# An eight-core two-layer attention and router kernel: reordered sums, masks, score inputs and gate projection

## The chip, the cores and the metric

The kernel runs on the eight cores of one Trainium2 chip. Each core has five in-order engines: TensorE (PE), VectorE (DVE), ScalarE (ACT), GpSimd (POOL) and SyncE (SP). The metric is the time of one execution in microseconds (us), that of the slowest core. Lower is better.

## The reference

Input `x` is 4 x 256 tokens x 256 channels. Four steps follow one another, and each adds to `x`:

```python
x = x + attn0(cond(x, f, f, w0, u0, c))   # 16 heads of 16, causal softmax
x = x + ffn0 (cond(x, f, f, w1, u1, c))   # router: top 2 of 8 experts on all tokens, then @ w3.T + b3
x = x + attn1(cond(x, f, f, w2, u2, c))   # 32 heads of 8, decaying linear attention, group norm, silu gate
x = x + ffn1 (cond(x, f, f, w3, u3, c))   # clip, round to fp8, one matrix
# cond(r, k, v): ek = exp(min(k, 30)); nf, df / nb, db = forward / backward scans
#   a = a * decay + ek*v, b = b * decay + ek, decay = exp(-exp(w)) * (0.5 + 0.5*sigmoid(sum(c)))
#   num = nf + nb - ek*v + euk*v;  den = df + db - ek + euk;  euk = exp(min(u + k, 30))
#   out = sigmoid(r) * num / max(den, 1e-8) * (0.8 + 0.2*sigmoid(sum(c)))
```

The inputs of the scans (`f`, called fside) do not depend on `x`, so all four pairs of scans can run ahead of the layer that needs them. Everything else is a chain.

## The kernel before, in words

Each core takes one batch and, in the second attention and the last matrix, its own half of the 256 tokens. Activations lie with channels on the 128 partitions, in two blocks (`k` or `kb` = 0, 1) of 128 channels, tokens along the free dimension. There are no hardware loops: each engine has one straight list of instructions, written by hand in the order in which it runs (SP from line 285, POOL 305, ACT 395, PE 557, DVE 894), and semaphores (`wait_ge`, `then_inc`) tie the lists together. An instruction that waits holds all that stands behind it on its engine. `link(...)` is an operation followed by a wait for its own end. A float32 matmul is two instructions in the trace; the eight PSUM banks are `bk(0)` to `bk(7)`.

The stages, with the lines that the change touches:

- **Head.** SP and ACT start the loads (287 to 299, 420 to 422). DVE clips fside (943) and makes the decay (945 to 949) from two exponentials of ACT (426 to 428). The scans (914 to 923) of layer 0 follow, `den` first. PE waits for the tiny load `offset`, reads it into a register (582, 583), runs 13 dummy matmuls (`keep_warm`, 585) and then adds up the scans of layer 0 with identity matmuls (589 to 610). DVE takes these sums (`den_max` 965, `gated` 987, which writes `z0`). `scan` of later layers, the mask products of ACT (`decay_mask`, 413) and sums on POOL (326 to 349) fill the time beside it.
- **First attention.** `project` (613) in four calls (677 to 680), each over both channel blocks; ACT copies the results out head by head (`heads`, 452). `row_scores` (620) adds a causal mask with four identity matmuls (567) and the head products (573). DVE takes row maxima (1010 to 1025) and puts them into `q` (1029). `column_scores` (636) gives the turned scores, ACT exponentiates them (459), PE weights the values (645 to 659) and turns them, DVE divides (1075 to 1082), PE applies `o0` (717).
- **Router and experts.** DVE makes `z1` (1092). PE applies `o0` a second time to banks 2 and 3 (`again`, 727) as the start of the next residual sum, makes the router products (737), the logit sum (744), the first part of `w3` (749), the identity matmul of `x` (750), the choice `chosen` (755), the expert matmuls (760, 765) and the last part of `w3` (771). DVE makes the logits, top 2, the block matrices `bd` and the gates (1104 to 1144), the numerator of layer 2 (1120, 1147, 1149), `zF` of block 0 (1157) and `quotient(2)` (1160) and a scan (1162); ACT has the gelu (518) and `zF` of block 1 (523), behind a table load (520).
- **Second attention.** DVE writes `z2` into `zpad` (1171), mixes neighbouring tokens (`mix_own`, `mix_front`, 1166) for k, v and g, and builds the score inputs `rm` (1193) and `rdec` (1196) from the r projection. PE: r (798), k (802), v (823), scores of block 0 (824), k and v by token (826, 828), gate projection g (830), state (836), scores of block 1 (839), then output sums (844, 851), variance (860) and `o1` (876, 881). `decay_scores` (1204) on DVE multiplies scores by the mask `wmask`. ACT copies, takes the gate's sigmoid (539), loads its exponential table (540), and makes reciprocals and norms (542 to 551). POOL adds up layer 3 (380 to 393).
- **Tail.** DVE: norm (1235 to 1245), four small numbers (1246 to 1250), fp8 rounding (1254 to 1275), output (1282).

## Time and profile before

| | us |
|---|---|
| three runs | 87.56, 87.30, 87.24; median 87.30 |
| the profiled execution | 87.48 |
| its span, slowest core (7) | 85.7 (spans of the eight: 84.3 to 85.7) |
| busy in the span: PE, DVE, ACT, POOL | 68.8, 71.7, 49.9, 24.0 |
| DMA | 8.50 MB, nearly all moved before 28 us and from 38 to 50 us |

The span runs from the first to the last instruction of a core; 1.8 us of the execution lie around it. A line of the timeline has start, busy time, engine, line of the kernel, operation, tiles (buffer numbers left out), the count of instructions merged and, in brackets, how long the engine was idle before and who released it. On DVE one instruction's busy time overlaps the next by some 0.07 us, so steps are read from start to start.

### The profile page before, as it was taken

The numbers are of one execution on the slowest core, as the hardware profiler recorded it, in microseconds if no ns is written. First come the engines' busy times: TensorE is split into PE (matmuls) and PEld (weight loads), VectorE is DVE, ScalarE is ACT, GpSimd is POOL, SyncE is SP. The second block draws the span as 40 slices with busy tenths as digits, with TensorE's granted clock in tenths as the row PEclk, the third lists the DMA queues.
The fourth block names the chain that finished last, engine by engine and source line by source line (L and its number), as shares of the span: only waits on it lengthen the run. The fifth ranks groups of instructions, "written<-read, shape, count | busy, mean of one in ns | idle before, by whom it ended". The sixth has DMA issues, their size and how long they took to land.

```text
span 85.6 us, 1648 instructions; the slowest of 8 cores (84.3 to 85.7 us)
## 1 busy us (share of the span) xinstructions
PE 68.8 (80%) x598; PEld 47.8 (56%) x599; DVE 71.7 (84%) x178; ACT 49.9 (58%) x114; POOL 24.0 (28%) x32
## 2 busy tenths in 40 slices
PE   0059998689999879999899997989799978978020
PEld 0023486458575436456767575857697866767010
DVE  0089929999995998999895999998999999976990
ACT  0555107659999996998859907593411183169200
POOL 7100000000079999990030050000028203900000
PEclk9999999999999999999999999999999999999975
DMA  0679899999860000009999900000000000000001
GB/s 11 178 148 161 244 284 325 343 322 313 291 264 22 0 0 0 0 0 161 188 211 214 211 12 0 0 0 0 0 0 0 0 0 8 0 4 0 0 0 61
DMA packets 2457, 8.50 MB, mean 99 GB/s; under 512 B 530, under 2 KB 1298, under 8 KB 1938
## 3 DMA queue, kind: packets, MB, share of 16 engines
q1 hardware_dynamic: 1872, 6.17, 24.7%
q0 software_dynamic: 288, 2.10, 12.7%
q10 hardware_dynamic: 290, 0.14, 0.6%
q8 instruction: 4, 0.07, 0.3%
q14 instruction: 3, 0.02, 0.1%
HBM read 8.27 MB, written 0.13 MB: 98 GB/s over the span
## 4 chain that ended last, share of the span: by engine, by line
PE 42%; DVE 34%; ACT 9%; issue 6%; DMA 3%; ACTq 1%; DVEq 1%
PE bank L580 7%; ACT probs L463 4%; PE bank L573 4%; PE bank L616 4%; DVE zaug L1166 4%; DMA offset<-in_offset 3%; DVE row_max L1022 3%; PE bank L567 3%; PE bank L851 2%; PE bank L720 2%; PE bank L649 2%; PE bank L688 2%; PE bank L737 2%; DVE fwd_odd L922 2%; PE bank L771 2%
## 5 line engine op out<-in xcount | busy, mean ns | idle before, releaser
L413 ACT ACTIVATE wmask<-consts,numbers 128x128 f32<-128x128 f32 x32 | 9.9, 392 | 0.8 <-DVE numbers L993 0.8
L580 PE MATMUL bank<-still 128*128 128x512 bf16 x14 | 6.1, 612 | 5.2 <-DMA offset<-in_offset 5.2
L407 ACT ACT_TABLE_LOAD x6 | 7.7, 1283 | 2.3 <-issue 2.2
L328 POOL TENSOR_TENSOR eu<-eu,fk 128x512 f32<-128x512 f32 x2 | 2.9, 1456 | 21.5 <-DVE bwd_odd L920 21.5
L567 PE MATMUL bank<-consts_bf 128*128 128x512 bf16 x24 | 6.7, 381 | 0.6 <-DVE q_heads L1029 0.4
L580 PEld LDWEIGHTS bank<-still 128*128 128x128 bf16 x15 | 2.0, 139 | 8.3 <-issue 8.2
L922 DVE TENSOR_TENSOR_SCAN fwd_even<-numbers,seq 128x256 f32<-128x256 f32 x8 | 6.4, 821 | 0.0
L463 ACT ACTIVATE probs<-bank 128x1024 f32<-128x1024 f32 x6 | 5.8, 1020 | 0.8 <-PE bank L573 0.8
L922 DVE TENSOR_TENSOR_SCAN fwd_odd<-numbers,seq 128x256 f32<-128x256 f32 (+1 forms) x8 | 5.6, 731 | 0.0
L920 DVE TENSOR_TENSOR_SCAN bwd_even<-seq,numbers 128x255 f32<-128x255 f32 x8 | 5.2, 669 | 0.0
L920 DVE TENSOR_TENSOR_SCAN bwd_odd<-seq,numbers 128x255 f32<-128x255 f32 (+1 forms) x8 | 5.1, 664 | 0.0
L1014 DVE TENSOR_REDUCE row_max<-bank 128x4 f32<-128x1024 f32 x4 | 4.8, 1212 | 0.0
L1211 DVE TENSOR_TENSOR probs<-bank,wmask 128x1024 f32<-128x1024 f32 x4 | 4.7, 1204 | 0.0
L380 POOL TENSOR_TENSOR eu<-eu,fown 128x256 f32<-128x256 f32 x1 | 0.7, 730 | 13.3 <-DVE rest L1193 13.3
L567 PEld LDWEIGHTS bank<-consts_bf 128*128 128x128 bf16 x24 | 2.2, 97 | 3.9 <-DVE q_heads L1029 1.5
L616 PE MATMUL bank<-z,weights 128*128 128x256 f32 x16 | 3.9, 386 | 0.2 <-DVE z L987 0.2
L937 DVE TENSOR_SCALAR numbers<-small 128x8 f32<-128x8 f32 x1 | 0.2, 171 | 4.2 <-DMA small<-in_small 4.2
L1166 DVE SCALAR_TENSOR_TENSOR zaug<-probs,small,k_heads 128x128 f32<-128x128 f32 x8 | 3.5, 489 | 0.0
L616 PEld LDWEIGHTS bank<-z,weights 128*128 128x128 f32 x16 | 2.9, 190 | 1.1 <-DVE z L987 0.6
L573 PE MATMUL bank<-k_heads,q_heads 32*128 32x256 f32 (+1 forms) x64 | 3.5, 342 | 0.0
L573 PE MATMUL bank<-q_heads,k_heads 32*128 32x256 f32 (+1 forms) x64 | 3.5, 342 | 0.0
L440 ACT ACTIVATE rec<-den 128x256 f32<-128x256 f32 x2 | 0.8, 417 | 4.2 <-DVE den L965 4.2
(242 smaller groups left out, 187.9 us busy)
## 6 DMA issues: line engine op xcount, KB each, us to landing
switch<-in_switch SPq DMA_DIRECT2D x1, 2048.0 KB, 15.8
wmask<-in_own POOLq DMA_DIRECT2D x2, 1024.0 KB, 11.3
weights<-in_weights SPq DMA_DIRECT2D x1, 1280.0 KB, 17.5
weights<-in_weights SPq DMA_DIRECT2D x1, 768.0 KB, 7.8
weights<-in_weights SPq DMA_DIRECT2D x1, 512.0 KB, 10.4
consts<-in_consts SPq DMA_DIRECT2D x1, 405.5 KB, 8.4
fk<-in_fside SPq DMA_DIRECT2D x1, 256.0 KB, 3.3
x<-in_x SPq DMA_DIRECT2D x1, 256.0 KB, 3.0
```

Of the source, the lines that this page charges most:

```text
L407: A.add_instruction(mybir.InstLoadActFuncSet(name=nc.get_next_instruction_name(), act_func_set_id=which))
L413: A.activation(wmask[:, h], const("negd"), ACT.Exp, scale=lam[:, h:h + 1]).then_inc(s["wmask"], 1)
L463: A.activation(probs[:, 2 * u + rp], pair(base + 2 * rp)[:].rearrange("p (b n) -> p b n", b=2), ACT.Exp, scale=D0 ** -0.5).then_inc(s["pro ...
L567: mm(four(base + g, n), identb, mask[kind].unsqueeze(1).to_broadcast([P, 512 // n, n]), start=True, stop=False)
L573: last = mm(four(base + g, n)[:, b], left(rows, e, c), right(rows, e, c), start=False, stop=(b == len(blocks) - 1), tile_position=(32 * g, 0))
L580: mm(bk(at), still[:, 0:P], still[:], start=True, stop=True)
L616: last = mm(bk(at)[:, 0:T], mat(name + "0")[:, k, o * P:(o + 1) * P], z0[:, k], start=(k == 0), stop=(k == NB - 1))
L920: return V.tensor_tensor_scan(b, seq[:, m, k, 1:T][:, ::-1], decay.to_broadcast([P, T - 1]), 0.0, ALU.add, ALU.mult)
L922: return V.tensor_tensor_scan(f, decay.to_broadcast([P, T]), seq[:, m, k], 0.0, ALU.mult, ALU.add)
L1014: V.reduce_max(wide_max(kb, rp), pair(base + 2 * rp)[:].rearrange("p (g e t) -> p g e t", g=2, e=2), axis=X).then_inc(s["max_done"], 1)
L1166: return V.scalar_tensor_tensor(dst, dz, col(MAA_COL[name] + k), z, ALU.mult, ALU.add)
L1211: V.tensor_tensor(masked[:, n].rearrange("p r n -> p (r n)"), pair((4, 0)[n % 2])[:], wmask[:, h:h + 8].rearrange("p h t -> p (h t)"), ALU ...
```

## The change

It does the following, from the head to the tail. Head: PE no longer waits for `offset` before its dummy matmuls; the register is read just ahead of the second attention. The clip and its exponential go in halves, the decay takes one DVE step fewer, two small DVE operations go behind the first scans, and the bf16 masks are loaded before the q, k, v weights. First attention: the four mask matmuls of the first scores move into the gaps of the sums of layer 0; `project` goes block by block; `add_u(2)` and its exponential `own_keys(2)` go later. Router: `again` is dropped, ACT copies the sum out (`x1`) and PE adds it back by identity; the numerator of layer 2 is added up on PE (`second_num`, 6 matmuls) where DVE did it; `zF` of block 0 goes to ACT ahead of its table load, that of block 1 to DVE. POOL does two of its products earlier and waits for the first scores before the sums of layer 3. Second attention: `rm` of block 1 is made on ACT, `rdec` in halves, the mixing for g goes behind the second masked product and the g projection behind the second scores. Gate terms: one DVE product and two ACT copies in place of four DVE products. Tail: the four small numbers go before the last norm, and the halving goes to ACT.

```diff
+            sp.dma_start(cbf[:], d["consts_bf16"]).then_inc(s["in_cbf"], 16)
             sp.dma_start(wall[:, 0:3], d["weights"][:, 0:3]).then_inc(s["in_qkv"], 16)
             sp.dma_start(consts[:, P:NCONST], d["consts"][:, P:NCONST]).then_inc(s["in_consts"], 16)
-            sp.dma_start(cbf[:], d["consts_bf16"]).then_inc(s["in_cbf"], 16)
...
-            pool.wait_ge(s["t_full"], NB)
+            pool.wait_ge(s["in_fown"], 16)
+            pool.wait_ge(s["euk3"], 1)
+            G.tensor_tensor(own_eukv[:], own_euk[:], fown[:], ALU.mult).then_inc(s["eukv"], 1)
+            pool.wait_ge(s["rec"], 2)
+            G.tensor_tensor(eu[:, 2, 1], fwds[0][:, 1], rec[:, 2], ALU.mult).then_inc(s["rec_used"], 1)
             G.memset(vm[:].rearrange("p g e c -> p (g e c)"), 0.0).then_inc(s["vm_cleared"], 1)
-            pool.wait_ge(s["rec"], 2)
-            pool.wait_ge(s["lg_full"], 1)
-            G.tensor_tensor(eu[:, 2, 1], fwds[0][:, 1], rec[:, 2], ALU.mult).then_inc(s["rec_used"], 1)
-            pool.wait_ge(s["rm"], 1)
-            pool.wait_ge(s["in_fown"], 16)
-            pool.wait_ge(s["euk"], 4)
-            G.tensor_tensor(own_eukv[:], own_euk[:], fown[:], ALU.mult).then_inc(s["eukv"], 1)
+            pool.wait_ge(s["score_full"], 1)
...
+            A.activation(tf, csum, ACT.Exp, scale=-1.0).then_inc(s["tf"], 1)
+            act.wait_ge(s["params"], 2)
             link(A.activation(dw, cw, ACT.Exp))
-            A.activation(tf, csum, ACT.Exp, scale=-1.0)
             A.activation(dw, dw, ACT.Exp, scale=-1.0).then_inc(s["decays"], 1)
-            act.wait_ge(s["clipped"], 1)
-            A.activation(seq[:, 1], seq[:, 0], ACT.Exp).then_inc(s["ek"], 1)
+            for k in range(NB):
+                act.wait_ge(s["clipped"], k + 1)
+                A.activation(seq[:, 1, k], seq[:, 0, k], ACT.Exp).then_inc(s["ek"], 1)
...
-            own_keys(2)
-            decay_mask(13, 22)
-            act.wait_ge(s["u_added"], 4)
-            A.activation(own_euk[:], own_eukv[:], ACT.Exp).then_inc(s["euk"], 1)
+            decay_mask(13, 23)
+            act.wait_ge(s["u3_added"], 1)
+            A.activation(own_euk[:], own_eukv[:], ACT.Exp).then_inc(s["euk3"], 1)
             act.wait_ge(s["den_max1"], 1)
             reciprocal(rec[:, 1], eu[:, 1, 1])
-            decay_mask(22, 28)
+            decay_mask(23, 30)
             exponentials(0)
-            decay_mask(28, H1)
+            own_keys(2)
+            decay_mask(30, H1)
             exponentials(1)
...
+                A.activation(x1[:, k], bk(SUM_BANK[k])[:, 0:T], ACT.Copy).then_inc(s["x1"], 1)
...
+            act.wait_ge(s["b2s"], 1)
+            act.wait_ge(s["e_full"], 1)
+            A.activation(zF[:, 0], bk(0)[:, 0:T], ACT.Identity, bias=b2s[:]).then_inc(s["experts0"], 1)
             load(SIGMOID_SET)
-            act.wait_ge(s["b2s"], 1)
-            act.wait_ge(s["e_full"], 2)
...
+            act.wait_ge(s["r1_full"], 1)
+            for e in range(GH):
+                last = A.activation(rm[:, 1, e], bk(1)[:, 0:OWN], ACT.Identity, scale=col(QUAD_COL + e), bias=0.0)
+            last.then_inc(s["rm_odd"], 1)
...
+                if kb == 0:
+                    act.wait_ge(s["gate_terms"], 1)
+                    for k in range(NB):
+                        A.activation(gbeta[:, k], gated_g[:, k], ACT.Identity, scale=col(BETA_COL + k),
+                                     bias=0.0).then_inc(s["gbeta"], 1)
...
-            pe.wait_ge(s["in_offset"], 16)
-            own = pe.value_load(offset[0:1, 0:1], min_val=0, max_val=OWN)
             pe.wait_ge(s["still"], 1)
             keep_warm(13)
...
+            pe.wait_ge(s["in_cbf"], 16)
+            masks("wide", 0, later, (3, 2))
...
+            masks("wide", 0, later, (1, 0))
...
-            project("q", 0, 4)
-            project("k", 0, 5)
-            project("q", 1, 6)
-            project("k", 1, 7)
-
-            pe.wait_ge(s["in_cbf"], 16)
+            for k in range(NB):
+                project("q", 0, 4, k)
+                project("k", 0, 6, k)
+            for k in range(NB):
+                project("q", 1, 5, k)
+            for k in range(NB):
+                project("k", 1, 7, k)
...
-            def again(k):
-                for o in range(NB):
-                    mm(bk(2 + o)[:, 0:T], mat("o0")[:, k, o * P:(o + 1) * P], zT[:, k], start=(k == 0), stop=False)
-
-            again(0)
...
-            again(1)
+
+            def second_num(k):
+                dst = bk(NUM_BANK[k])[:, 0:T]
+                mm(dst, ident, eu[:, 2, 0, k], start=True, stop=False)
+                mm(dst, ident, fwds[0][:, 0, k], start=False, stop=False)
+                mm(dst, ident, bwds[0][:, 0, k], start=False, stop=True).then_inc(s["num_sum2"], 1)
+
+            pe.wait_ge(s["eukv"], 3)
+            pe.wait_ge(s["num_scans2"], 1)
+            second_num(0)
             pe.wait_ge(s["lgr"], 1)
             mm(bk(1)[:, 0:E], const("ones"), lgr[:], start=True, stop=True).then_inc(s["logit_full"], 1)
-
-
-            for o in range(NB):
+            second_num(1)
+
+            def third(o):
+                pe.wait_ge(s["x1"], o + 1)
+                mm(bk(SUM_BANK[o])[:, 0:T], ident, x1[:, o], start=True, stop=False)
                 for k in range(NB):
-                    mm(bk(2 + o)[:, 0:T], mat("w3")[:, k, o * P:(o + 1) * P], z1[:, k], start=False, stop=False)
-                mm(bk(2 + o)[:, 0:T], ident, x[:, o], start=False, stop=False)
-                if o == 0:
-                    pe.wait_ge(s["in_expert"], 16)
-                    pe.wait_ge(s["hot"], 1)
-                    pe.wait_ge(s["in_consts"], 16)
-                    mm(bk(1)[:, 64:64 + TOPK * EB], const("place"), hot[:].rearrange("p k c -> p (k c)"), start=True,
-                       stop=True).then_inc(s["chosen_full"], 1)
+                    mm(bk(SUM_BANK[o])[:, 0:T], mat("w3")[:, k, o * P:(o + 1) * P], z1[:, k], start=False, stop=False)
+
+            third(0)
+            pe.wait_ge(s["in_expert"], 16)
+            pe.wait_ge(s["in_consts"], 16)
+            pe.wait_ge(s["hot"], 1)
+            mm(bk(1)[:, 64:64 + TOPK * EB], const("place"), hot[:].rearrange("p k c -> p (k c)"), start=True,
+               stop=True).then_inc(s["chosen_full"], 1)
+            third(1)
...
+                if kb == 1:
+                    pe.wait_ge(s["num2"], NB)
...
+            pe.wait_ge(s["in_offset"], 16)
+            own = pe.value_load(offset[0:1, 0:1], min_val=0, max_val=OWN)
             keep_warm(2, 4)
...
-                pe.wait_ge(s["rm"], kb + 1)
                 if kb == 0:
+                    pe.wait_ge(s["rm"], 1)
                     pe.wait_ge(s["kown"], 1)
                     pe.wait_ge(s["gel"], 4)
-                    pe.wait_ge(s["rdec"], 1)
+                    pe.wait_ge(s["rdec"], NB)
                 else:
+                    pe.wait_ge(s["rm_odd"], 1)
                     pe.wait_ge(s["masked"], 2)
                 for e in range(GH):
...
-            pe.wait_ge(s["mixg"], 1)
-            channels(7, "g1", lambda k: mixg[:, k]).then_inc(s["g_full"], 1)
...
             rwkv_scores(1)
+            pe.wait_ge(s["mixg"], 1)
+            channels(7, "g1", lambda k: mixg[:, k]).then_inc(s["g_full"], 1)
...
-            V.tensor_scalar(seq[:, 0], fk[:], 30.0, None, ALU.min).then_inc(s["clipped"], 1)
-
+            for k in range(NB):
+                V.tensor_scalar(seq[:, 0, k], fk[:, k], 30.0, None, ALU.min).then_inc(s["clipped"], 1)
+
+            dve.wait_ge(s["tf"], 1)
+            link(V.tensor_scalar(tf, tf, 2.0, 2.0, ALU.mult, ALU.add))
+            half_c = step(V.reciprocal(csum, tf))
             dve.wait_ge(s["decays"], 1)
-            link(V.tensor_scalar(tf, tf, 1.0, None, ALU.add))
-            link(V.reciprocal(csum, tf))
-            link(V.tensor_scalar(dfac, csum, 0.5, 0.5, ALU.mult, ALU.add))
-            link(V.tensor_scalar(dec, dw, dfac, None, ALU.mult))
+            after(half_c)
+            link(V.scalar_tensor_tensor(dec, csum.to_broadcast([P, 2 * LAYERS]), 0.5, dw, ALU.add, ALU.mult))
...
-            add_u(2)
...
+            add_u(2)
             wvm_ready = step(V.reduce_sum(wvm[:], mat("v1").rearrange("p k (h c) -> p (k h) c", c=D1), axis=X))
             max_into_q(1)
...
-            scans(2, 0, False)
+            scan(2, 0, False, 0)
...
-                return step(V.tensor_tensor(eu[:, 2, 0, k], eu[:, 2, 0, k], rec[:, 2, k], ALU.mult))
+                dve.wait_ge(s["num_sum2"], k + 1)
+                V.tensor_tensor(eu[:, 2, 0, k], bk(NUM_BANK[k])[:, 0:T], rec[:, 2, k], ALU.mult).then_inc(s["num2"], 1)
...
-            num_back = step(scans(2, 0, True))
+            scan(2, 0, False, 1)
+            scans(2, 0, True).then_inc(s["num_scans2"], 1)
...
-            after(num_back)
-            both = step(V.tensor_tensor(fwds[0][:, 0], fwds[0][:, 0], bwds[0][:, 0], ALU.add))
+            dve.wait_ge(s["rec"], 2)
+            for k in range(NB):
+                num_times(k)
...
-            after(both)
-            dve.wait_ge(s["eukv"], 3)
-            link(V.tensor_tensor(eu[:, 2, 0], eu[:, 2, 0], fwds[0][:, 0], ALU.add))
-            dve.wait_ge(s["rec"], 2)
-            num_times(0)
-            num2 = num_times(1)
...
-            dve.wait_ge(s["e_full"], 1)
-            V.tensor_scalar(zF[:, 0], bk(0)[:, 0:T], b2s[:], None, ALU.add).then_inc(s["experts0"], 1)
-            after(num2)
+            dve.wait_ge(s["e_full"], 2)
+            V.tensor_scalar(zF[:, 1], bk(1)[:, 0:T], b2s[:], None, ALU.add).then_inc(s["experts1"], 1)
+            dve.wait_ge(s["num2"], NB)
...
-            for k in range(NB):
-                V.tensor_tensor(rm[:, k], outer(bk(k)[:, 0:OWN], GH), inner(col(QUAD_COL, GH), OWN),
-                                ALU.mult).then_inc(s["rm"], 1)
+            V.tensor_tensor(rm[:, 0], outer(bk(0)[:, 0:OWN], GH), inner(col(QUAD_COL, GH), OWN),
+                            ALU.mult).then_inc(s["rm"], 1)
             dve.wait_ge(s["decay_rows"], 1)
-            V.tensor_tensor(rdec[:], pair(0)[:].rearrange("p (k n) -> p k n", k=NB)[:, :, 0:OWN], wp[:],
-                            ALU.mult).then_inc(s["rdec"], 1)
+            V.tensor_tensor(rdec[:, 0], bk(0)[:, 0:OWN], wp[:, 0], ALU.mult).then_inc(s["rdec"], 1)
             after(front)
             mix_front(mixk, "k").then_inc(s["mixk"], 1)
+            dve.wait_ge(s["rm_odd"], 1)
+            V.tensor_tensor(rdec[:, 1], bk(1)[:, 0:OWN], wp[:, 1], ALU.mult).then_inc(s["rdec"], 1)
             mix_front(mixv, "v").then_inc(s["mixv"], 1)
-            mix_own(mixg, "g").then_inc(s["mixg"], 1)
...
             decay_scores(1)
+            mix_own(mixg, "g").then_inc(s["mixg"], 1)
...
-            for k in range(NB):
-                for dst, by in ((gbeta, col(BETA_COL + k)), (ggamma, gam2[:, k:k + 1])):
-                    last = V.scalar_tensor_tensor(dst[:, k], sgate[:, k], by, bk(7)[:, k * OWN:(k + 1) * OWN],
-                                                  ALU.mult, ALU.mult)
-            last.then_inc(s["gate_terms"], 1)
+            V.tensor_tensor(flat(gated_g[:]), flat(sgate[:]), bk(7)[:, 0:M], ALU.mult).then_inc(s["gate_terms"], 1)
...
+                V.tensor_scalar(half[:, k], whole[:, k], FP8_MOST, -FP8_MOST, ALU.min, ALU.max).then_inc(s["clamped"], 1)
+            for k in range(NB):
                 V.tensor_scalar(q8[:, 0, k], whole[:, k], 128.0, -128.0, ALU.min, ALU.max, saturate=False)
             for k in range(NB):
+                dve.wait_ge(s["halved"], k + 1)
+                steps_of[k] = step(V.tensor_scalar(q_low[:, k], q8[:, 1, k], 64.0, -64.0, ALU.min, ALU.max))
```

Not shown: the same banks under new names (`SUM_BANK` 2, 3; `NUM_BANK` 6, 7; the sums of layer 0 in banks 4 to 7), the norm's first product with `gam2` as its scalar, the move of the four small numbers.

## Rows read from the trace of the kernel before

**Rows 1.** Page, part 4: the chain that ended last, share by engine

```profile
PE 42%; DVE 34%; ACT 9%; issue 6%; DMA 3%; ACTq 1%; DVEq 1%
```

**Rows 2.** Timeline of PE, head: start, busy, engine, line, operation, count, idle before

```profile
5.12 5.72 PE L580 MATMUL bank<-still 128*128 128x512 bf16 x13 [5.12 <-DMA offset<-in_offset]
...
18.45 3.29 PE L616 MATMUL bank<-z,weights 128*128 128x256 f32 x14 [0.22 <-DVE z L987]
```

**Rows 3.** Timeline of DVE, head

```profile
5.67 0.15 DVE L948 TENSOR_SCALAR numbers<-numbers 128x1 f32<-128x1 f32 x1
...
6.12 0.69 DVE L922 TENSOR_TENSOR_SCAN fwd_even<-numbers,seq 128x256 f32<-128x256 f32 x1
...
12.45 0.42 DVE L965 SCALAR_TENSOR_TENSOR den<-bank,sig 128x256 f32<-128x256 f32 x1 [1.79 <-PE bank L598]
13.67 0.42 DVE L965 SCALAR_TENSOR_TENSOR den<-bank,sig 128x256 f32<-128x256 f32 x1 [0.20 <-PE bank L595]
```

**Rows 4.** Windows: us, PE busy (x), PEld, DVE, ACT, POOL, PEclk, DMA share, GB/s

```profile
14.40:18.40 4.00, 2.79 (x11) 1.65 (x10) 3.84 (x12) 3.01 (x10) 0.00 (x0) 1.00 1.04 308
79.50:82.40 2.90, 0.02 (x1) 0.03 (x1) 2.79 (x16) 0.36 (x2) 0.00 (x0) 1.00 0.00 0
83.00:84.00 1.00, 0.00 (x0) 0.00 (x0) 0.53 (x2) 0.00 (x0) 0.00 (x0) 0.50 0.00 0
```

**Rows 5.** Timeline of ACT and DVE, first attention

```profile
25.64 0.60 ACT L477 ACTIVATE vaug<-bank 128x512 f32<-128x512 f32 x1 [0.17 <-PE bank L688]
36.51 3.86 ACT L463 ACTIVATE probs<-bank 128x1024 f32<-128x1024 f32 x4
27.85 2.36 DVE L1022 TENSOR_REDUCE row_max<-bank 128x8 f32<-128x1024 f32 x2 [0.88 <-PE bank L573]
34.08 0.69 DVE L1029 TENSOR_TENSOR q_heads<-q_heads,bank 128x512 f32<-128x512 f32 x1 [0.42 <-PE bank L632]
```

**Rows 6.** Source line 1039: count, duration ns min/median/max, first and last start

```profile
L1039 DVE TENSOR_SCALAR eu<-fown,small x2: 274/388/501, 26.3 to 26.7; 128x128 f32<-128x128 f32 x2
```

**Rows 7.** Timeline of PE, router and experts

```profile
48.99 1.13 PE L729 MATMUL bank<-zT,weights 128*128 128x256 f32 x4
52.36 0.41 PE L755 MATMUL bank<-hot,consts 128*128 128x68 f32 x2 [0.51 <-issue]
52.61 1.08 PE L749 MATMUL bank<-z,weights 128*128 128x256 f32 x4
53.96 1.89 PE L760 MATMUL bank<-z,bd 128*128 128x256 f32 x8
57.88 1.99 PE L771 MATMUL bank<-rec,weights 128*128 128x256 f32 x8 [0.31 <-DVE rec L1157]
```

**Rows 8.** Timeline of DVE and ACT, experts to the start of the second attention

```profile
57.35 0.48 DVE L1157 TENSOR_SCALAR rec<-bank,b2s 128x256 f32<-128x256 f32 x1
58.48 1.26 DVE L920 TENSOR_TENSOR_SCAN bwd_odd<-seq,numbers 128x255 f32 x2
60.10 0.88 DVE L1171 SCALAR_TENSOR_TENSOR k_heads<-sig,numbers,ratio 128x256 f32<-128x256 f32 x2 [0.35 <-ACT sig L526]
61.61 0.61 DVE L1166 SCALAR_TENSOR_TENSOR zaug<-probs,small,k_heads 128x128 f32<-128x128 f32 x2
...
64.53 2.27 DVE L1166 SCALAR_TENSOR_TENSOR zaug<-probs,small,k_heads 128x128 f32<-128x128 f32 x4
67.25 1.21 DVE L1211 TENSOR_TENSOR probs<-bank,wmask 128x1024 f32<-128x1024 f32 x1
```

**Rows 9.** Timeline of PE and ACT, second attention

```profile
67.82 1.05 PE L783 MATMUL bank<-probs,weights 128*128 128x128 f32 x8
70.07 1.17 PE L815 MATMUL bank<-rest,q_heads 32*128 32x128 f32 x32 [0.51 <-DVE probs L1211]
76.13 0.28 ACT L546 ACTIVATE eu<-bank 128x128 f32<-128x128 f32 x1
79.41 0.45 ACT L555 ACTIVATE sig<-bank 128x128 f32<-128x128 f32 x2
```

115 lines of the change are left out of this document (62 added, 53 removed).

## Prediction

> **What bounds the kernel now.** I read first the chain of waits by engine [rows 1]: PE 42% and DVE 34% of the span, so there is no single bound but a relay, and each edit has to be followed through its own stage on its own engines. The timelines of the four engines say who was late at each hand-over; that is the view on which the sum rests. Four places matter.
>
> At the head, PE starts its 13 dummy matmuls only at 5.12 us, after the load `offset`, and they last until about 10.7 [rows 2]. The sums of layer 0 queue behind them, so DVE idles 1.79 us ahead of the first `den_max` and 0.20 us ahead of the second [rows 3]. In the first attention DVE idles 0.88 us before the narrow maxima and 0.42 us before line 1029, and ACT is full [rows 5]. In the router and experts DVE was the later engine: PE waits 0.51 us ahead of the choice and 0.31 us ahead of the last part of `w3` [rows 7]. In the second attention DVE was late again: the four mixing products at 64.53 take 2.27 us, and the masked products start at 67.25 [rows 8].
>
> Times below are those of the profile of before; where a stage starts earlier, only its change against before is carried on.
>
> **Head.** *Dummy matmuls.* With no `offset` to wait for they can start after a memset that ends at about 1 us, so 13 of them at 0.44 us (5.72 / 13) end near 6.8 [rows 2]. DVE's first sum is then waited for by nobody: the scans feed PE directly. DVE gets back 1.79 + 0.20 us of idle time [rows 3] and 0.08 us of overlap at each of the two places: 2.15. *Decay.* One linked step is gone (0.15 busy at 5.67, 0.20 with its wait), the halves let ACT's exponential of fside begin one half operation sooner, and two small operations move off the front: I take 0.42 off the scan that begins at 6.12 [rows 3]; the bounds are 0.2 (the step alone) and 0.5. The two moved operations come back behind the scans at 0.08 each, 0.16. *Masks* of the first scores, four bf16 matmuls, fall in PE's waits between scans and cost nothing; without that cover they would cost 0.9. Their load now goes ahead of the weights of q, k, v, which are wanted at about 15 us; half a microsecond later is covered. Head: -2.15 - 0.42 + 0.16 = **-2.41**.
>
> **First attention.** `project` by blocks and scores without masks bring PE forward by about 1.3 us, for 14 instructions took 3.3 us from 18.45 [rows 2] and two fewer are left by then, and the four masks took 0.9. But ACT is next: its copies of the heads, table of masks and value copy run without a gap but for 0.17 us at 25.64 [rows 5], so only 0.1 us reaches the narrow maxima. `add_u(2)`, two DVE operations of together 0.5 us, leaves a place where DVE later idles 0.88 and goes to one where it idles 0.42 [rows 5]. It now runs while POOL works. The nearest row for that is line 1039, the same kind of operation beside POOL: 501 ns for the first, 274 for the second [rows 6]. So I add 0.3: 0.5 + 0.3 - 0.42 - 0.09, about +0.3, put `q` with its maxima 0.2 to 0.3 late. ACT covers it: it began the second exponentials at 36.51 [rows 5] from a queue that loses four masks and gains `own_keys(2)` and two, 1.1 against 1.17 us. **0**, between -0.1 and +0.9.
>
> The Trainium skill (SBUF — State Buffer, Who interferes with whom) says that VectorE in a two-port mode and GpSimd lock each other out for a whole instruction, and names `tensor_scalar` as able to enter such a mode. By that rule each half of `add_u(2)` could stand behind one POOL product. The trace bears out the delay of the first, 501 against 274 ns, and not of the second.
>
> **Router.** `again(0)` ran ahead of `z1` and `again(1)` behind the router products, so dropping them frees 0.13 us ahead and 1.1 us behind [rows 7]. What comes in is more. Six instructions of this size go from 52.61 to the next group at 53.96 in 1.35 us [rows 7], so 0.225 each, for `second_num` too. From the end of the router products, 48.99 - 0.13 = 48.86, PE's list is now: `second_num(0)` 1.35, the logit sum 0.25 (as the choice, 52.36 to 52.61), `second_num(1)` 1.35, `third(0)` 1.35. That is 53.16, where the choice could start at 52.36 [rows 7]: it is 0.8 late, although `hot` is now ready near 51.9, since DVE's scan there no longer runs beside a POOL product. The step that was taken from DVE is thus put ahead of what DVE waits for. On from 53.16: choice 0.25, `third(1)` 1.35, eight instructions of `bd` 1.80, eight of the experts 1.80: 58.36. `zF` of block 0, on ACT ahead of its table load, is in time. The sum of block 1 is ready at about 58.4, and DVE then has `zF`, `quotient(2)` and `gam2` (57.35 to 58.48, 1.13), the pair of scans (1.26) and 0.03 before `z2`: 60.82, against 60.10 [rows 8]. ACT's sigmoid is ready earlier, at 58.36 + 1.60 = 59.96, as after 57.88 [rows 7]. So `z2` is **+0.70**. Bounds: 0 if PE overlaps more than this, +1.1 if each new instruction costs one more hand-over.
>
> Reading `offset` on PE cost 0.9 us between the load and 5.12 [rows 2]; it now stands between the end of `w3` near 60.1 and the r projection, which waits for `z2` until 61.2 there. With two dummy matmuls it fits. If `z2` came at 60.1 it would not, and cost up to 0.6.
>
> **Second attention and tail** (from `z2` on, counted on the clock of before). The four mixing products at 64.53 take 2.27 us while POOL adds up layer 3; without POOL, the two at 61.61 took 0.61 [rows 8]. The product for `rm` of block 1 goes to ACT, that for g goes behind. DVE reaches the first masked product at about 65.1 and waits for the scores, which come at 65.95 where DVE took them at 67.25 [rows 8]: 1.3 us ahead. Then the lead is eaten. DVE has the mixing for g (0.6) in its way, so masked products 3 and 4 end 0.75 ahead. PE does the second scores at 68.95 where they stood at 70.07, and the g projection, 1.0 us, which was done at 67.82 beside waits [rows 9], now stands between them and the output sums: these start 0.45 ahead, and stay so to the last. On ACT the g sigmoid, a table load of 1.28 and two reciprocals end at 73.7, just in time for the first variance. Then two new copies of `gbeta`, 0.27 each, stand before the squares of block 1, which would be ready at 75.7 and go at 76.2, where they went at 76.13 [rows 9]. So **0** to +0.1 arrives at the last norm. The four small numbers (0.75 on DVE) now lie in a wait; the sigmoid of the output is tied by ACT's table load at 79.41 [rows 9], so only 0.13 of it comes through. The halving on ACT runs beside DVE and saves 0.12. Together **-0.25**, between -1.0 (the squares keep the lead) and +0.6 (ACT's chain from the g projection passes 74.2 and drags the variance).
>
> **Sum.** -2.41 + 0 + 0.70 - 0.25 = -1.96. The profiled execution took 87.48 us, so 85.5; it lies 0.18 above the median of 87.30, which gives **85.3 us**.
>
> **Rivals.** *(a) The tail's lead survives.* If the gate copies and the g projection hide, the last stage gives -0.9 instead of -0.25 and the router +0.5: 84.5. For it speaks the 1.3 us that DVE gains in mixing, against it that PE and ACT each get 0.5 to 1 us of work in that same stretch.
>
> *(b) The router costs more and the tail turns:* +1.1 and +0.3 give -1.0, so 86.3. For it: PE has no idle time left there, every term is serial.
>
> *(c) The clock falls; this one can end slower.* Before, the dummy matmuls ran directly into queued sums. Now they end near 6.8 and 12 sums of 0.43 and the four masks are spread to 16 us, some 6 us of work in 9. Against a fall: from 14.40 to 18.40 before, PE had only eleven instructions, and they went at 2.4 GHz all the same; the granted clock is 1.00 there [rows 4]. It fell to 0.50, 1.2 GHz, only behind 2.9 us with nothing [rows 4], and the longest gap now is about 1.1. If it falls, the last sum is 0.43 late and 12 instructions of `project` take 5.4 instead of 2.7; ACT hides part. With the clock back as the projections end the loss is 1.7: 87.0. With it still at 1.2 through scores and values (2.9 us at full clock, from 22.5 to 25.6) it is 3 to 4.6, so 88.3 and more. It decides from about 2.5 us of loss. It would be enough on one core of eight. The Trainium skill (TensorE: Matmul & The Clock Gate, HAM oscillation — how this bites in real kernels) describes waits between bursts of matmuls that throttle the clock again at each burst; by it the sparse head is where to look, and the 87.0 and 88.3 above are what it would do here.
>
> *(d) The head isn't won,* because something other than PE holds the first sum (the load of `x`, or the masks' load in front of PE's second group): -0.5 in place of -2.41, so 87.2. Against it: `x` is in at 7 us, and DVE's scans alone reach 10.3.
>
> **How the numbers follow.** Forecast 85.3, its own range 84.7 to 85.9, chance 0.55; (a) 0.15; (b) 0.14; (c) 0.06 near 87.0 and 0.05 at 88.3; (d) 0.05. The range 84.2 to 86.6 takes in the forecast, (a) and (b) and most of their bounds, and leaves out (c) and (d). A change under 0.5% (0.44 us) can't be told from none here. Faster by more than that: the forecast, (a), (b) and a part of the rest, 0.86; within it 0.08 (most of (d) and the milder (c)); slower 0.06.
>
> **What would show it.** In the profile of the changed kernel: dummy matmuls from about 1.1 us and no idle time of DVE ahead of the two `den_max`; `z0` 2.4 earlier; PE without a gap from the router products to `w3` and the choice 0.8 later against `z1`; DVE, not ACT, last before `z2`, with 0.7 us more from `z1` to `z2`; a wait of DVE for the first scores; squares of block 1 right behind `gbeta` on ACT. Matmuls of 0.43 per instruction after 8 us would mean (c). Wrong would be the forecast if PE's new list were shorter than 9.5 us from router products to the end of the experts, or if ACT's chain behind the g projection ended past 74.2.

## Result, and the profile after the change

| | before | after |
|---|---|---|
| median of 20 executions | 87.37 us (86.92 to 87.73) | 86.98 us (86.54 to 89.01) |
| ratio, 95% interval | | 0.9953 [0.9933, 0.9973] |
| profiled execution | 87.48 us | 87.55 us |
| spans of its eight cores | 84.3 to 85.7 | 84.5 to 84.9 |
| outside the slowest span | 1.8 us | 2.65 us |

The change is worth 0.4 us, where 2.0 were forecast, and 85.3 us lies outside what was measured. A core's slips stay with it, so I read milestones on all eight cores and take the difference of their medians, profile after against profile before (negative: earlier). Some executions of every kernel here, the kernel before included, have one or more cores at a lower mean clock and take 1 to 8 us longer: medians count them, ratios and comparisons don't, and for the last four kernels that leaves one execution of five of `m_four`, of seven of `m_four_consts` and of five of `b_warm_early` (the others took 88.7 us and more), and none of six of `m_scan_consts`.

| milestone | after - before | step's change | forecast for the step |
|---|---|---|---|
| `z0`, block 1 | -2.21 | -2.21 | -2.41 |
| narrow maxima of the first attention | -2.60 | -0.39 | -0.1 |
| second maximum into `q` | -1.13 | +1.47 | +0.2 to +0.3, covered behind it |
| `z1` | -1.30 | -0.17 | 0 |
| choice of experts | -0.45 | +0.85 | +0.8 |
| `z2` | -0.62 | +0.68 from `z1` | +0.70 |
| first masked product | -1.94 | -1.32 | -1.3 |
| last sigmoid | -0.61 | 0.0 from `z2` | 0 |
| last VectorE operation | -0.95 | -0.33 from `z2` | -0.25 |

One row is off by some 1.2 us at its place, and nothing covered it; the others are within 0.3. The chain of waits by engine stands against [rows 1]:

```profile
PE 42%; DVE 31%; ACT 13%; issue 5%; DMA 4%; DVEq 1%
```

VectorE's timeline (start, busy, engine, line, operation, count, idle before with its releaser), core 0, against [rows 3, 5]:

```profile
10.12 0.40 DVE L1008 SCALAR_TENSOR_TENSOR den<-bank,sig 128x256 f32<-128x256 f32 x1
...
11.03 0.40 DVE L1008 SCALAR_TENSOR_TENSOR den<-bank,sig 128x256 f32<-128x256 f32 x1
...
24.76 2.36 DVE L1064 TENSOR_REDUCE row_max<-bank 128x8 f32<-128x1024 f32 x2 [1.00 <-PE bank L596]
...
29.89 2.03 DVE L972 TENSOR_SCALAR eu<-fk,small 128x256 f32<-128x256 f32 x2
31.84 0.67 DVE L1096 TENSOR_REDUCE wvm<-weights 128x64 f32<-128x512 f32 x1
32.44 0.67 DVE L1071 TENSOR_TENSOR q_heads<-q_heads,bank 128x512 f32<-128x512 f32 x1
```

Both `den_max` now follow without a wait: the head is won. The two halves of `add_u(2)` take 2.03 us where the forecast allowed 0.8. The source line of the operation (count, duration in ns min/median/max, first and last start) and GpSimd's timeline beside it:

```profile
L972 DVE TENSOR_SCALAR eu<-fk,small x6: 343/346/1351, 6.9 to 30.6; 128x256 f32<-128x256 f32 x6
```

```profile
29.23 1.27 POOL L351 TENSOR_TENSOR eu<-eu,rec 128x512 f32<-128x512 f32 x1
30.46 1.31 POOL L352 TENSOR_TENSOR eu<-eu,rec 128x512 f32<-128x512 f32 x1
```

A half by itself takes 346 ns, the last one 1351. The products end at 30.50 and 31.77, the pair of halves at 31.92: each half began beside a running product and ended just behind that product's end. TensorE and ScalarE then wait for `q` (timelines of both, against [rows 5]):

```profile
33.17 0.39 PE L582 MATMUL bank<-consts_bf 128*128 128x512 bf16 x1 [1.57 <-DVE q_heads L1071]
```

```profile
34.70 4.01 ACT L467 ACTIVATE probs<-bank 128x1024 f32<-128x1024 f32 x4 [1.24 <-PE bank L596]
```

ScalarE idles 1.24 us ahead of the exponentials: the cover that the forecast had named wasn't there.

TensorE in the router, against [rows 7]:

```profile
47.19 0.70 PE L767 MATMUL bank<-eu,consts 128*128 128x256 f32 x2
...
48.59 0.28 PE L775 MATMUL bank<-lgr,consts 128*128 128x8 f32 x2
48.73 0.68 PE L767 MATMUL bank<-eu,consts 128*128 128x256 f32 x2
...
50.11 0.59 PE L780 MATMUL bank<-xc,consts 128*128 128x256 f32 x2
...
51.41 0.33 PE L788 MATMUL bank<-hot,consts 128*128 128x68 f32 x2
...
52.92 1.89 PE L796 MATMUL bank<-z,bd 128*128 128x256 f32 x8
54.65 1.89 PE L801 MATMUL bank<-probs,bd 128*128 128x256 f32 x8
56.38 1.94 PE L807 MATMUL bank<-rec,weights 128*128 128x256 f32 x8
```

There is no idle time in any of these rows: the list was full, as forecast. VectorE and ScalarE behind it, against [rows 8, 9]:

```profile
51.78 0.49 DVE L1170 TENSOR_TENSOR bd<-bank,consts 128x128 f32<-128x128 f32 x2 [0.89 <-PE bank L788]
...
56.65 0.48 DVE L1197 TENSOR_SCALAR rec<-bank,b2s 128x256 f32<-128x256 f32 x1 [1.65 <-PE bank L801]
...
58.97 0.86 DVE L1211 SCALAR_TENSOR_TENSOR k_heads<-sig,numbers,ratio 128x256 f32<-128x256 f32 x2
...
64.80 1.22 DVE L1250 TENSOR_TENSOR probs<-bank,wmask 128x1024 f32<-128x1024 f32 x1 [0.82 <-PE bank L854]
...
78.60 0.61 DVE L1296 SCALAR_TENSOR_TENSOR zT<-sig,numbers 128x128 f32<-128x128 f32 x2 [0.64 <-ACT sig L570]
```

```profile
70.13 0.39 ACT L549 ACTIVATE sig<-bank 128x256 f32<-128x256 f32 x1 [3.01 <-PE bank L819]
...
74.45 0.68 ACT L565 ACTIVATE eu<-eu,small 128x128 f32<-128x128 f32 x2
75.04 0.25 ACT L556 ACTIVATE eu<-bank 128x128 f32<-128x128 f32 x1
```

`z2` follows VectorE's own scans without a wait, and the first masked product waits 0.82 us for the scores. From `z2` to that product 1.3 us were won, and none of it is left at the sigmoid.

### The profile page after: what moved, and what is told of

Same layout as the page of the kernel before. It is cut to its first block, busy times and chain, and to the rows that moved or that the text cites. A ratio compares the mean times of both kernels' runs of the same rounds, so it can differ in the third digit from the quotient of the medians.

```text
span 84.7 us, 1660 instructions; the slowest of 8 cores (84.5 to 84.9 us)
## 1 busy us (share of the span) xinstructions
PE 68.9 (81%) x603; PEld 48.3 (57%) x603; DVE 69.1 (82%) x171; ACT 52.2 (62%) x125; POOL 23.5 (28%) x32
## 3 DMA queue, kind: packets, MB, share of 16 engines
q0 software_dynamic: 288, 2.10, 12.8%
## 4 chain that ended last, share of the span: by engine, by line
PE 42%; DVE 31%; ACT 13%; issue 5%; DMA 4%; DVEq 1%
DMA small<-in_small 4%; DVE bwd_even L960 4%; PE bank L596 4%; PE bank L825 3%; DVE eu L972 3%; DVE row_max L1064 3%; PE bank L854 3%; DVE row_max L1056 3%; PE bank L836 2%; PE bank L890 2%; PE bank L819 2%; DVE fwd_even L962 2%; PE bank L759 2%; PE bank L674 2%; ACT k_heads L460 2%
## 5 line engine op out<-in xcount | busy, mean ns | idle before, releaser
L384 POOL TENSOR_TENSOR fwd_odd<-fwd_odd,bwd_odd 128x256 f32<-128x256 f32 x1 | 0.6, 637 | 21.7 <-PE bank L854 21.7
L962 DVE TENSOR_TENSOR_SCAN fwd_odd<-numbers,seq 128x256 f32<-128x256 f32 (+1 forms) x8 | 5.1, 672 | 0.0
L972 DVE TENSOR_SCALAR eu<-fk,small 128x256 f32<-128x256 f32 x6 | 3.2, 581 | 0.0
L890 PE MATMUL bank<-probs,vaug 128*32 128x128 f32 x64 | 3.2, 276 | 0.0
```

The lines of the kernel that those rows point to most:

```text
L890: last = mm(bk(3 - kb)[32 * g:32 * g + 32, 0:OWN], vm[:, 4 * kb + g, e], masked[:, 2 * kb + g // 2, g % 2, e * P:(e + 1) * P], start=False ...
L962: return V.tensor_tensor_scan(f, decay.to_broadcast([P, T]), seq[:, m, k], 0.0, ALU.mult, ALU.add)
L972: last = V.tensor_scalar(eu[:, l, 0, k], fk[:, k], col(U_COL[l] + k), 30.0, ALU.add, ALU.min)
```

## Experiments

Times are medians; each ratio is against the kernel before, run on the same chip. "Stage" numbers are differences of the medians over cores of the profiles, and "the control" is the changed kernel run again.

**The changed kernel again** (`a_control`), no edit.

> The changed kernel itself, as the mark for the runs beside it on the same chip. Every theory: 86.5 to 87.3 us; from the second masked sum of q to the narrow maxima (DVE line 1064 to the second line 1071) about 7.7 us, against 6.2 in the kernel before.

86.95 us, ratio 0.9928 [0.9904, 0.9953]: its interval overlaps that of the result. Its milestones are within 0.15 us of those of the result's profile. In its profile cores 2 and 3 (mean clock 0.94) fall 1.2 us behind the others between the first masked product and the last sigmoid, and are left out there.

**`add_u(2)` back ahead of the fourth pair of scans** (its old place; `a_addu_back`):

```diff
+            add_u(2)
             scans(1, 0, False)
...
-            add_u(2)
```

> Changed kernel, with add_u(2) alone put back before the fourth pair of scans, own_keys(2) left late. Theory of the lock (its two DVE operations took 2.03 us instead of 0.5 because POOL's two products held the shared port): narrow maxima unchanged, since DVE idles 1.0 us ahead of them, the second sum into q 1.3 to 1.5 us earlier, and all of it arrives at the end: 85.5 to 85.8 us. Rival (ACT's own_keys(2) between the exponentials is what costs, or the relay behind it takes the lead back): 86.6 to 87.0 us.

86.30 us, 0.9858 [0.9807, 0.9908]. Stages against the control: second maximum into `q` -1.45, `z1` -1.35, `z2` -1.34. The loss vanishes with the move and stays vanished, as the first theory has it. The time gained only 0.65 against the control, and the forecast of the first theory, 85.5 to 85.8, was missed. In two of the three executions that count the slowest span is 83.3 and 83.4 us, where the control has 84.8 to 85.3, so the 1.35 to 1.5 us arrived; but the time outside the span is 2.5 and 2.8 us there, where it is 1.75 to 1.95 in the control. In the third the slowest core is late (84.6). The profiled execution shows how one core can be late: core 7's masks (ScalarE's timeline, core 7):

```profile
16.05 2.46 ACT L414 ACTIVATE wmask<-consts,numbers 128x128 f32<-128x128 f32 x8 [3.15 <-DMA consts<-in_consts]
```

Its span is 85.3 us against 82.7 to 83.3 of five others; cores 0 and 1, at a mean clock of 0.94 to 0.95, have 84.5 and 84.4. On six of eight cores of the changed kernel, too, the masks wait for the constants (start 13.87 to 15.17, idle before up to 2.60 us; ScalarE's timeline, core 3), and on none before the change:

```profile
15.17 2.45 ACT L414 ACTIVATE wmask<-consts,numbers 128x128 f32<-128x128 f32 x8 [2.60 <-DMA consts<-in_consts]
```

**The reverse: the kernel before with `add_u(2)` and `own_keys(2)` moved to their new places, with the division of the masks around them, and nothing else** (`b_addu_late`):

```diff
-            add_u(2)
             scans(1, 0, False)
...
             dve.wait_ge(s["in_rwkv"], 16)
+            add_u(2)
...
-            own_keys(2)
-            decay_mask(13, 22)
+            decay_mask(13, 23)
...
             exponentials(0)
+            own_keys(2)
```

> Kernel before, with add_u(2) and own_keys(2) alone moved to where the change has them. Theory of the lock: the two halves of add_u(2) take about 2 us instead of 0.5, DVE's second sum into q comes 1.3 to 1.5 us later, end 1.2 to 1.4 later: 88.6 to 88.8 us. Theory of the prediction (a delay of 0.3 for the first half only, covered by ACT): 87.4 to 87.6 us.

88.59 us, 1.0162 [1.0092, 1.0232]: 1.1 us slower. Stages: narrow maxima -0.96 (on seven cores the dummy matmuls took 4.3 to 5.1 us, where they took 5.6 to 5.7 on seven in the profile before), second maximum into `q` +0.09, so the move costs 1.05, as the theory of the lock had it. VectorE and GpSimd of the slowest core, timelines:

```profile
25.86 1.50 DVE L1038 TENSOR_SCALAR eu<-fown,small 128x128 f32<-128x128 f32 x2
...
32.76 1.62 DVE L932 TENSOR_SCALAR eu<-fk,small 128x256 f32<-128x256 f32 x2
```

```profile
26.01 1.27 POOL L336 TENSOR_TENSOR eu<-eu,fwd_odd 128x512 f32<-128x512 f32 x1
...
31.62 1.27 POOL L348 TENSOR_TENSOR eu<-eu,rec 128x512 f32<-128x512 f32 x1
32.85 1.39 POOL L349 TENSOR_TENSOR eu<-eu,rec 128x512 f32<-128x512 f32 x1
```

The pair ends at 34.38, again just behind the end of the product, 34.24. It began 0.13 us before the end of the first product, not 0.6 as above, so its first half lost nothing and the pair took 1.62 instead of 2.03. The row at 25.86 is a third case, and the telling one: it is the very pair on which the forecast's price rested [rows 6], and here it takes 1.50 us and ends at 27.36, behind the product that ends at 27.28. The prediction's own theory (87.4 to 87.6) fell with this run.

**The last pair of scans ahead of the wait for `e_full`** (`a_scan_first`):

```diff
+            scans(3, 1, True).then_inc(s["scan_done"], 1)
             dve.wait_ge(s["b2s"], 1)
...
-            scans(3, 1, True).then_inc(s["scan_done"], 1)
```

> Changed kernel, with the pair of backward scans of layer 3 put ahead of DVE's wait for the second expert sum, where DVE idles 1.65 us. Theory that DVE's serial work behind that sum, and not the sigmoid of ACT, sets z2: z2 0.5 us earlier (from 1.04 behind the sigmoid's start to 0.52), end 0.4 to 0.5 earlier: 86.4 to 86.6 us. Rival (PE's list alone sets z2): no change, 87.0 us.

86.58 us, 0.9896 [0.9848, 0.9943]. `z2` is 0.38 earlier than in the control; now it waits 0.66 us for ScalarE's sigmoid. So VectorE was last before `z2`, as predicted, by some 0.4 us.

**The choice of experts ahead of `third(0)`** (`a_choice_early`):

```diff
-            third(0)
             pe.wait_ge(s["in_expert"], 16)
...
+            third(0)
             third(1)
```

> Changed kernel, with the choice matmul of the router ahead of third(0). Theory that PE's list as a whole bounds this stage: the choice comes 1.2 us earlier and DVE's block matrices too, but the last part of w3 starts within 0.1 us of where it did, and so does z2: 86.9 to 87.1 us. Rival (the late choice is what costs, through DVE's chain behind it): z2 0.5 to 0.8 earlier, 86.2 to 86.5 us.

87.57 us, 1.0007 [0.9971, 1.0042]. The choice comes 0.97 earlier than in the control, `w3` and `z2` 0.40 later. TensorE's timeline in the slowest core:

```profile
50.59 0.59 PE L769 MATMUL bank<-bwd_even,consts 128*128 128x256 f32 x2
51.28 0.41 PE L787 MATMUL bank<-hot,consts 128*128 128x68 f32 x2
51.52 0.65 PE L780 MATMUL bank<-xc,consts 128*128 128x256 f32 x2
```

TensorE now gets to the choice 0.26 us later than its pace of 0.43 per pair would have it, since it waits for `hot`, and does the same work behind it. An earlier choice gains nothing; what counts is when the list is through. The first theory had `w3` within 0.1 and the rival had `z2` earlier, so both missed: the wait itself made it worse. The time is 0.6 above the control's, but not by the slowest span (median 85.05 us, in the control 85.1): the difference lies outside it, as in `a_addu_back`.

**The numerators of the first source on VectorE, as before the change** (`a_num_dve`), 12 identity instructions fewer on TensorE:

```diff
-            pe.wait_ge(s["num_scans2"], 1)
-            second_num(0)
...
-            second_num(1)
...
+            both = step(V.tensor_tensor(fwds[0][:, 0], fwds[0][:, 0], bwds[0][:, 0], ALU.add))
...
+            link(V.tensor_tensor(eu[:, 2, 0], eu[:, 2, 0], fwds[0][:, 0], ALU.add))
```

> Changed kernel, with the numerator of layer 2 added up on DVE again (one sum behind hot, one sum and two products behind wvc, in DVE's idle time) and the 12 identity instructions of PE dropped. Theory that these 12 instructions, 2.6 us, are serial on PE: the choice 0.9 to 1.3 earlier (then hot is last), last part of w3 0.9 to 1.3 earlier, z2 0.7 to 1.0 earlier: 86.0 to 86.4 us. Rival (they are hidden): z2 within 0.2.

85.42 us, 0.9772 [0.9725, 0.9819]. Against the control the choice is 1.32 earlier and `z2` 1.24. TensorE's timeline:

```profile
48.35 0.39 PE L772 MATMUL bank<-lgr,consts 128*128 128x8 f32 x2 [0.99 <-DVE lgr L1144]
48.59 0.68 PE L776 MATMUL bank<-xc,consts 128*128 128x256 f32 x2
...
55.28 1.94 PE L801 MATMUL bank<-rec,weights 128*128 128x256 f32 x8
```

TensorE waits 0.99 us for the logits now, so part of the 2.7 us taken off its list is idle time, and the rest is gain. It is more than the theory had for `z2` (0.7 to 1.0). The step is worth more undone (1.2) than the router's term in the forecast (0.70), since that was a sum against another list, `again(1)` included.

**The copies of `gbeta` behind the squares of block 1** (`a_gbeta_late`):

```diff
                 A.activation(squares[:, kb], bk(3 - kb)[:, 0:OWN], ACT.Square).then_inc(s["squares"], 1)
+                if kb == 1:
+                    act.wait_ge(s["gate_terms"], 1)
...
-                if kb == 0:
-                    act.wait_ge(s["gate_terms"], 1)
```

> Changed kernel, with ACT's two gbeta copies behind the squares of block 1 instead of ahead of them. Theory that the copies hold the squares: squares 0.5 to 0.6 us earlier, the second variance and the last norm with them, end 0.4 to 0.5 earlier: 86.4 to 86.6 us. Rival (the output sums on PE come too late anyway): within 0.1 of the changed kernel.

86.05 us, 0.983 [0.9776, 0.9884]. `z2` as in the control (+0.03); from `z2` to the last sigmoid it is 18.61 us, on the six cores of the control 19.12. So the two copies held the squares up, by 0.5 us. The time gained 0.9, more than the stages show and than the theory had.

**The named part undone** (`a_gate_back`): the gate projection ahead of the second scores, its mixing ahead of the second masked product.

```diff
             tokens(3, wvc[:], mixv, 0).then_inc(s["v1_full"], 1)
+            pe.wait_ge(s["mixg"], 1)
+            channels(7, "g1", lambda k: mixg[:, k]).then_inc(s["g_full"], 1)
...
             mix_front(mixv, "v").then_inc(s["mixv"], 1)
+            mix_own(mixg, "g").then_inc(s["mixg"], 1)
```

> Changed kernel, with the part that the change names undone: the g projection back behind the two projections by token (ahead of the state), the mixing for g back ahead of the first masked product. Theory: the mixing falls into DVE's 0.8 us wait for the first scores and is free there, half of the projection falls into PE's 0.5 us wait ahead of the state, and the projection no longer stands between the second scores and the output sums: output sums and last norm 0.5 us earlier, 86.4 to 86.6 us. Rival (behind the scores it fills a wait): 87.2 us or more.

85.76 us, 0.9813 [0.9762, 0.9864]. Against the result's profile the first masked product stands at -0.10, the last sigmoid at -0.91. Timelines of TensorE and ScalarE, core 2:

```profile
66.57 1.05 PE L819 MATMUL bank<-probs,weights 128*128 128x128 f32 x8
...
68.00 1.17 PE L854 MATMUL bank<-rest,q_heads 32*128 32x128 f32 x32
```

```profile
67.66 0.38 ACT L549 ACTIVATE sig<-bank 128x256 f32<-128x256 f32 x1 [0.51 <-PE bank L819]
68.06 1.28 ACT L408 ACT_TABLE_LOAD   x1
```

On the same core of the changed kernel, which reaches the first masked product 0.32 us later, the scores start at 68.18, the projection at 69.28 and the sigmoid at 70.48. With the part undone the projection runs mostly where TensorE waited anyway, the scores are 0.14 later for it counted from that product, and the output sums no longer stand behind it; the sigmoid and its table load are 2.5 us earlier, in ScalarE's waits. The masked product loses nothing by the mixing for g ahead of it. So the part that gave the change its name costs 0.8 us. The theory had 0.5 and 86.4 to 86.6: right in kind, too small.

**All four put back together** (`m_four`; `add_u(2)`, `gbeta`, gate projection and mixing, numerators), the edits as above.

> The changed kernel with four of its parts put back: add_u(2) ahead of the fourth pair of scans, the gate's copies behind the squares of block 1, the gate projection and the g half of the mixing ahead of the scores, the first source's numerators on VectorE. One at a time, and read at the last VectorE instruction against the changed kernel, they were worth 1.2, 0.5, 0.85 and 1.2 us. If the terms add (the first three lie in different stages, the fourth in the router), the last VectorE instruction stands 3.0 to 3.8 us earlier and the time is 83.1 to 84.2 us. Rival: the gate's copies and the gate projection both feed the same wait of sig3, and the numerators and the two sums of the router meet the same list of TensorE, so half of it is lost: 84.6 to 85.4 us.

83.01 us in the one execution that counts, with 87.27 for the kernel before on that chip (median of six). Against the result's profile: second maximum into `q` -1.71, `z2` -2.79, last sigmoid -4.11, last VectorE operation -4.14. The head is 0.25 earlier there, which leaves 3.9, against a sum of 3.75 of the single edits: the terms add, and the rival of a shared half fell.

**The same with the constants' transfer ahead of the weights of q, k, v** (`m_four_consts`):

```diff
-            sp.dma_start(wall[:, 0:3], d["weights"][:, 0:3]).then_inc(s["in_qkv"], 16)
             sp.dma_start(consts[:, P:NCONST], d["consts"][:, P:NCONST]).then_inc(s["in_consts"], 16)
+            sp.dma_start(wall[:, 0:3], d["weights"][:, 0:3]).then_inc(s["in_qkv"], 16)
```

> m_four with one more edit: the transfer of the constants is issued ahead of that of the q, k and v weights. If the late constants hold up single cores (3.15 us in one core of a_addu_back, up to 2.60 us in the changed kernel), ScalarE's first masks wait for the constants on no core, the slowest core comes within 0.7 us of the median core at the end, and the time is 0.2 to 0.8 us below m_four's. Rival: the weights then come later by as much and the first projections wait for them, so the spread stays and the time is within 0.3 us of m_four's or above it.

82.51 us, again one execution. The masks start at 13.06 to 13.30 on all cores, each behind VectorE (ScalarE's timeline):

```profile
13.30 2.45 ACT L414 ACTIVATE wmask<-consts,numbers 128x128 f32<-128x128 f32 x8 [0.81 <-DVE numbers L1030]
```

In `m_four` seven cores waited for the constants, up to 2.33 us. The spans of the eight cores lay between 80.1 and 81.2 us and now lie between 80.3 and 80.7. The weights land up to 2 us later than in `m_four`, at 12.9 to 14.65 us, still ahead of the first projections. The median core has gained nothing (80.35 and 80.5), the slowest 0.5. With one execution each, the 0.5 us between the two times is the size of that spread and not a measurement of its own.

**Numerators on TensorE again, the scans first** (`m_scan_consts`):

> As m_four_consts, but the numerators stay on TensorE as in the changed kernel, and the last pair of scans is issued ahead of the wait for e_full instead (alone worth 0.5 us). If the identity instructions of the numerators and the place of the scans are two claims on the same stretch between exp2 and z2, this is 0.6 to 1.0 us above m_four_consts. Rival: with the scans out of the way TensorE's list is no longer what the router waits for, and the two are within 0.3 us.

Up to `z1` it is equal to `m_four_consts` within 0.06 us on the medians; `z2` is 0.82 later, the last VectorE operation 0.8. In its profile two cores ran at a mean clock of 0.84; the comparison is made on the other six, whose spans are 81.1 to 81.6. The first theory holds: the identity instructions cost 0.8 even with the scans out of the way.

**The kernel before with TensorE's read of `offset` moved, and nothing else** (`b_warm_early`):

```diff
-            pe.wait_ge(s["in_offset"], 16)
-            own = pe.value_load(offset[0:1, 0:1], min_val=0, max_val=OWN)
...
+            pe.wait_ge(s["in_offset"], 16)
+            own = pe.value_load(offset[0:1, 0:1], min_val=0, max_val=OWN)
```

> The kernel before with one edit: TensorE reads its offset register behind the first attention's identity sums and not ahead of the warm-up. If the head's gain is the earlier warm-up's alone, warm-up starts near 1.1 us, z0 stands 1.9 to 2.4 us earlier and the end 1.6 to 2.4 us earlier: 85.0 to 85.8 us. Rival: the gain of the head needs the changed order of loads and of VectorE's list too, or a core's late constants take it back: 86.2 to 87.3 us.

The read went, as the change has it, to just ahead of the second attention. From `z0` to the last sigmoid every milestone is 2.10 to 2.12 earlier than before, so the early warm-up makes 2.1 us of the head alone. And no core waits for the constants (ScalarE's timeline, core 3):

```profile
13.24 2.44 ACT L413 ACTIVATE wmask<-consts,numbers 128x128 f32<-128x128 f32 x8 [0.81 <-DVE numbers L993]
```

The time of its one execution that counts is 88.08 us, though, above the 87.27 of before. Seven spans are 83.2 to 83.9; core 2's is 86.3. Windows of core 2 and core 3 (us, busy PE, PEld, DVE, ACT, POOL, then the granted clock):

```profile
7.00:9.00 2.00, 1.19 (x4) 0.59 (x4) 2.00 (x6) 0.92 (x2) 0.00 (x0) 1.00 0.87 194
9.00:12.80 3.80, 3.52 (x9) 2.81 (x10) 2.70 (x6) 1.27 (x5) 0.00 (x0) 0.56 0.97 248
```

```profile
9.00:12.80 3.80, 3.33 (x14) 1.98 (x13) 3.80 (x9) 1.67 (x4) 0.00 (x0) 1.00 1.03 298
```

And TensorE's timeline of core 2:

```profile
7.60 0.68 PE L593 MATMUL bank<-bwd_even,consts 128*128 128x256 f32 x2
9.28 1.12 PE L596 MATMUL bank<-eu,consts 128*128 128x256 f32 x2 [1.00 <-ACT eu L435]
10.19 1.06 PE L589 MATMUL bank<-fwd_even,consts 128*128 128x256 f32 x2
```

TensorE had waited 0.60 us, done two sums (four instructions) and waited 1.00 us more; behind that its clock was granted at half, 1.2 GHz, the pairs of instructions follow each other every 0.85 to 0.91 us instead of 0.43, and the second `den_max` comes at 12.99 instead of 11.1 to 11.8. At the last VectorE operation core 2 is still 1.7 us behind the median. This is rival (c) of the prediction, on one core of eight. The other 1.1 us by which its span is longer lie behind that operation: its output lands 2.8 us after the issue, where it took 1.7 before the change. Neither theory on record had it; the stages fit the first, the time neither.

## Why the prediction was wrong

- **Head, -2.41:** right in kind and near in size: -2.21 at `z0`, -2.60 at the narrow maxima, where -2.5 was forecast; `b_warm_early` shows -2.10 of it from the warm-up alone, for which the sum had -2.15.
- **First attention, 0 with bounds -0.1 and +0.9:** this step failed. `add_u(2)` was to be 0.3 us slower beside GpSimd, 0.8 in place of 0.5, and the delay "covered by ACT". It took 2.03 us, the maximum into `q` lost 1.47 (the forecast's own sum with 2.03 in it gives 1.5), `z1` lost 1.30, outside the bound, and ScalarE idled 1.24 us instead of covering. Two runs show it from both sides: +1.05 when it is moved, with `own_keys(2)`, in the kernel before, -1.45 when it alone is moved back in the changed one. The price came from a single pair (501 and 274 ns) [rows 6]. GpSimd's timeline beside it, core 7 before the change:

```profile
25.42 1.27 POOL L334 TENSOR_TENSOR fwd_odd<-fwd_odd,bwd_odd 128x512 f32<-128x512 f32 x1
26.77 1.33 POOL L336 TENSOR_TENSOR eu<-eu,fwd_odd 128x512 f32<-128x512 f32 x1
```

  The pair began at 26.27. The first half waited 0.2 us for the product that ends at 26.69, and the second slipped in before the next one. The 274 was read as "no lock"; the same pair took 1.50 us in `b_addu_late`. The Trainium skill (SBUF — State Buffer, Who interferes with whom) has it that of VectorE in a two-port mode and GpSimd whichever issues first blocks the other for its whole instruction. The prediction weighed this rule and set it aside. The trace agrees with it: a half that takes 346 ns by itself, and that began 0.11 us behind the start of a product, took 1351 ns and ended 0.15 us behind the product. By that rule, an estimate, the term would have been 1.2 to 1.5 us larger and the forecast 86.5 to 86.8.
- **Router, +0.70 at `z2`:** right (+0.68), and by the named engines: TensorE's list, VectorE last, choice 0.85 late. The choice moved alone gains nothing, the numerators moved alone 1.2 us. But one of the prediction's own signs of being wrong came up: the list from the router products to the end of the experts, forecast at 9.5 us, took 9.2 (47.19 to 56.38). VectorE took 0.2 us more from there to `z2` than the sum had, so that two small misses cancel; that part is luck.
- **Second attention and tail, -0.25:** -0.33, right in size, and the lead of 1.3 was eaten where I said: gate projection and mixing 0.8, `gbeta` 0.5. The two don't overlap: with both put back in `m_four`, `z2` to the last sigmoid takes 1.3 us less.
- **Masks' load ahead, "half a microsecond later is covered":** wrong on single cores. The 160 KB of bf16 masks now go ahead not only of the weights but of the constants behind them. By the traces the constants landed at 10.9 to 13.3 us before (median 12.65) and land at 12.5 to 15.1 (median 14.05) with the change, 1.4 us later, while the head ends 2.2 us earlier. The early head alone doesn't bring the wait: `b_warm_early`, with the old order of loads, has it on no core (landings at 11.1 to 13.8), and `m_four_consts`, with the constants ahead of the weights, on none either. In the changed order it is 0.98 to 2.33 us on seven cores of `m_four`, of which 0.81 is idle anyway. In the result's profile the two latest cores, 4 and 3, copy their values 0.2 and 0.7 us late by it (23.09 and 23.52, where their own `z0` would have them at 22.88 and 22.78), most of it hidden behind `add_u(2)`.
- **From the stages to the time:** the last VectorE operation is 0.95 earlier, the time only 0.4. So of the 1.6 us that were missed 1.0 lies in the stages and 0.6 behind them. In the profiles the output lands 0.7 us later on core 0 (2.4 us from its issue, where it was 1.7) and up to 0.4 later on the others, so the spans are 0.8 shorter. The profile before had seven cores with long dummy matmuls, 5.6 to 5.7 us; its median span, 85.45, is 0.4 to 0.65 above that of the other executions of that kernel (84.8 to 85.05, by chip), its slowest, 85.7, only 0.1 to 0.2 above theirs (85.5 to 85.6). With the change the slowest is 85.0 over all executions compared, so the slowest core gained 0.5 to 0.6. In four of 17 of these, 0.4 to 0.9 us more than the usual 1.8 lies outside the span.
- **Rivals:** (a) and (b) fell in the total, since both put the loss elsewhere, though 86.3 was nearer than 85.3. (d) fell. (c) didn't occur in the profile of the changed kernel (granted clock 1.00 in the head), but it did in `b_warm_early`. Three of the 20 executions of the changed kernel have one core with a span of 86.3 or 86.4 and a mean clock of 0.969 to 0.971, 1.8 to 2.0 us above the median core. That would fit (c); their traces weren't recorded, so it stays open.
